# Two-layer cross-attention with a mixture of experts: order of the sparse experts' indices, additions and fetches

**Trace summary.** How to read it: one execution, slowest core, us unless ns; L and a number is a source line. 1 busy time by engine, 2 the same in 40 slices (tenths; PEclk the granted TensorE clock), 3 DMA queues, 4 the chain that set the end, 5 groups by cost and what they waited for, 6 DMA issues and landing times.

```text
span 535.9 us, 9437 instructions
## 1 busy us (share of the span) xinstructions
PE 414.2 (77%) x3403; PEld 310.5 (58%) x3403; DVE 271.8 (51%) x862; ACT 186.4 (35%) x382; POOL 217.3 (41%) x386
## 2 busy tenths in 40 slices
PE   2577989699989999898987669102589798886897
PEld 1343656466657988787987669100256565554476
DVE  3515657457634566696433212044265757864471
ACT  1343444445454444210202212101133345555532
POOL 8813123106242601057789100477832452526220
PEclk9888999899988999998997788655556769988799
DMA  8572779251000010100211221425551424300002
GB/s 255 138 233 63 214 251 250 64 138 37 15 2 2 1 40 1 40 7 21 67 40 63 90 78 35 94 51 103 93 139 22 118 57 108 77 20 1 1 21 59
DMA packets 41791, 41.68 MB, mean 78 GB/s; under 512 B 19494, under 2 KB 31797, under 8 KB 41746
## 3 DMA queue, kind: packets, MB, share of 16 engines
q1 hardware_dynamic: 37584, 37.05, 25.2%
q0 software_dynamic: 2048, 2.99, 3.1%
q10 hardware_dynamic: 2112, 1.05, 0.7%
HBM read 24.26 MB, written 18.02 MB: 79 GB/s over the span
## 4 chain that ended last, share of the span: by engine, by line
PE 52%; POOL 13%; issue 12%; DVE 7%; DMA 6%; ACT 5%; SPq 5%; POOLq 0%; ACTq 0%; DVEq 0%
PE bank L1450 7%; PE bank L1401 6%; POOL xe L627 5%; PE bank L1552 5%; PE bank L1674 4%; ACT pT L731 3%; PE bank L1419 3%; PE bank L1698 3%; PE bank L1707 3%; DMA qs<-qx 2%; PE bank L1400 2%; PE bank L1425 2%; DMA xnT_all<-xe 2%; POOL y_early L590 2%; PE bank L1546 2%
## 5 line engine op out<-in xcount | busy, mean ns | idle before, releaser
L1013 DVE TENSOR_REDUCE negmax<-bank 128x4 fp32r<-128x480 f32 x128 | 83.6, 657 | 78.7 <-PE bank L1401 78.0
L1401 PE MATMUL bank<-kd,qs 128*128 128x480 f32 x128 | 73.8, 580 | 8.2 <-issue 5.0
L731 ACT ACTIVATE pT<-bank 120x512 f32<-120x512 f32 x128 | 67.0, 598 | 25.7 <-PE bank L1425 14.5
L1552 PE MATMUL bank<-w2b,hid 128*128 128x128 f32 x512 | 62.3, 278 | 0.0
L1552 PEld LDWEIGHTS bank<-w2b,hid 128*128 128x128 f32 x512 | 60.8, 193 | 1.3
L1450 PE MATMUL bank<-pT,vb 120*18 120x128 f32 x1024 | 47.2, 310 | 16.8 <-ACT pT L731 14.1
L543 POOL COPY vb<-vals 120x128 f32<-120x128 f32 x32 | 9.3, 295 | 100.8 <-PE bank L1450 92.2
L1450 PEld LDWEIGHTS bank<-pT,vb 120*18 120x18 f32 x1024 | 25.6, 106 | 30.2 <-issue 26.7
L1319 PE MATMUL bank<-ident,xs 128*128 128x128 f32 x32 | 6.8, 351 | 44.8 <-POOL xs L509 44.8
L1401 PEld LDWEIGHTS bank<-kd,qs 128*128 128x128 f32 x128 | 28.1, 220 | 22.2 <-issue 10.9
L627 POOL DMA_INDIRECT xe<-tokens,index x32 | 33.5, 1048 | 14.4 <-issue 9.4
(11 more groups left out here) (246 smaller groups left out, 850.6 us busy)
## 6 DMA issues: line engine op xcount, KB each, us to landing
qs<-qx SPq DMA_DIRECT2D x32, 192.0 KB
kd<-kx SPq DMA_DIRECT2D x128, 45.0 KB
qx<-qh SPq DMA_DIRECT2D x16, 256.0 KB, 3.0
kx<-hid SPq DMA_DIRECT2D x3, 720.0 KB, 6.6
qx<-ql SPq DMA_DIRECT2D x8, 256.0 KB, 3.1
w1b<-in_w SPq DMA_DIRECT2D x8, 256.0 KB, 2.7
w2b<-in_w SPq DMA_DIRECT2D x8, 256.0 KB, 3.2
kx<-yo_all SPq DMA_DIRECT2D x2, 960.0 KB, 8.7
```

Source lines behind the costliest of these rows:

```text
L731: nc.scalar.activation(pT[0:S2, j, :, :], ST[j][0:S2, :].rearrange("k (g q) -> k g q", g=G), ACT.Exp, scale=SCALE).then_inc(a["probs"], 1)
L1013: V.tensor_reduce(negmax[:, g, :, MAXROW], SQ[(5 * b + g) % 2][:, 0:J * S2].rearrange("p (j k) -> p j k", j=J), X, ALU.max, negate=True).t ...
L1401: T.matmul(dst, qs[b // TT % 2][:, g, b % TT, :], kd[b % 3][:, g, :, :].rearrange("p j k -> p (j k)"), start=(l == 1), stop=True).then_inc ...
L1552: last = T.matmul(bank[s % 2][:, b * D:(b + 1) * D], hid[s % 2][:, k, b * P:(b + 1) * P], w2b[s // TG][:, k, :], start=(k == 0), stop=(k = ...
```

**Starting point.**

| | before |
|---|---|
| time, median of 3 runs | 532.58 us (531.35 to 536.87) |
| profiled execution, its time | 537.84 us |
| profiled execution, its span | 535.9 us |
| TensorE matmuls busy | 414.2 us (77%) |
| VectorE busy | 271.8 us (51%) |
| ScalarE busy | 186.4 us (35%) |
| GpSimd busy | 217.3 us (41%) |
| granted TensorE clock, mean | 0.86 |
| chain of waits 220 to 385 us: scatter xe L627 | 16.1% |
| the same: DMA xnT_all<-xe | 6.6% |

**Task.**

```python
probs = softmax(xf @ Wr)
topk_probs, topk_experts = top_k(probs, 2)
cap = ceil(t * 2 * 1.25 / 8)                     # 640 of t = 2048 rows
for e in range(8):
    gate = sum(where(topk_experts == e, topk_probs, 0))
    vals, idx = top_k(where(has, gate, -inf), cap)
    h = relu(xf[idx] @ W1[e]) @ W2[e]            # 128 -> 512 -> 128
    y = y.at[idx].add(vals[:, None] * h)
```

**Patch.** VectorE works out the row indices ahead of the activations of the first two groups of expert 2, without the sums of gates (share), which come later; TensorE turns the slots ahead of the first up projection of expert 2. The 32 early additions, two runs of 16 before, are done eight at a time with groups 0 to 3 (after the activations of groups 2 to 5). Rows of sparse experts get three buffers instead of two, the fetches of w1 and w2 are apart, with semaphores of their own, and the fetches stand in another order; the copies that round and split the up weights of experts 6 and 7 come two steps earlier.

```diff
@@ buffers of rows
-            return xnT_all[:, j % 2 * CAP:j % 2 * CAP + CAP]
+            return xnT_all[:, j % 3 * CAP:j % 3 * CAP + CAP]
@@ SyncE
+            def load_up(e):
+                p = e % 2
+                sp.wait_ge(w_split[p], e // 2)
+                sp.dma_start(w1b[p][:, :], t["w1"][e]).then_inc(ld_s[p], 16)
+
+            def load_down(e):
+                p = e % 2
+                sp.wait_ge(m_down[1], (6, 8, 9, 10)[e - 4])
+                sp.dma_start(w2b[p][:, :, :], t["w2"][e].rearrange("(k p) d -> p k d", p=P)).then_inc(ld_e[p], 16)
...
-                elif j > 1:
-                    sp.wait_ge(rows_turned, j - 1)
-                sp.dma_start(loaded(j), rows(xe, j).rearrange("p c d -> p (c d)")).then_inc(rows_in[j % 2], 16)
+                elif j > 2:
+                    sp.wait_ge(rows_turned, j - 2)
+                sp.dma_start(loaded(j), rows(xe, j).rearrange("p c d -> p (c d)")).then_inc(rows_in[j % 3], 16)
...
-            for e in range(2, 5):
+            for e in range(2, 4):
                 sp.wait_ge(m_down[1], 2 * e - 2)
                 load_expert(e, e % 2)
-            load_rows(0)
-            sp.wait_ge(m_down[1], 8)
-            load_expert(5, 1)
-            load_rows(1)
+            load_up(4)
+            load_up(5)
+            load_down(4)
+            load_up(6)
+            for j in range(3):
+                load_rows(j)
+            load_down(5)
+            load_up(7)
             for j in range(SPARSE):
                 store_rows(2 * j)
+                if j == 0:
+                    load_rows(3)
                 if j < 2:
-                    sp.wait_ge(m_down[1], 2 * TG + j + 1)
-                    load_expert(6 + j, j)
-                    load_rows(j + 2)
+                    load_down(6 + j)
                 store_rows(2 * j + 1)
@@ ScalarE
-                act.wait_ge(m_up[KT - 1], (DENSE - 2, DENSE, DENSE + 2, DENSE + 4)[j])
+                act.wait_ge(m_up[KT - 1], (DENSE - 2, DENSE - 1, DENSE, DENSE + 2)[j])
...
-                if s in (3, 5):
-                    round_weights(5 + s // 2, DENSE + s - 1)
+                if s in (1, 3):
+                    round_weights(6 + s // 2, DENSE + s + 1)
@@ VectorE
                 for n, choice in enumerate((first, rc[:, :, 0:SPARSE])):
-                    for dst, of in ((r16[:, n, :], slot[:, :, :]), (share[:, n, :], gates)):
-                        link(V.tensor_tensor(part, of, choice, ALU.mult))
-                        link(V.tensor_reduce(dst, part, X, ALU.add))
-                    link(V.tensor_scalar(index[:, n, :], r16[:, n, :], -1.0, float(ROWS), ALU.mult, ALU.add))
-                V.tensor_copy(need[:, :], before[:, :]).then_inc(slot_ready, 1)
+                    link(V.tensor_tensor(part, slot[:, :, :], choice, ALU.mult))
+                    link(V.tensor_reduce(r16[:, n, :], part, X, ALU.add))
+                V.tensor_scalar(index[:, :, :], r16[:, 0:2, :], -1.0, float(ROWS), ALU.mult, ALU.add).then_inc(slot_ready, 1)
...
+            def add_early(tg):
+                for n in range(2):
+                    add_tiles(tg, lambda b: y_early[n][:, TT * tg + b, :], lambda x_b: gate[:, x_b, n:n + 1])
...
+            slots()
             relu(1, 0)
             relu(1, 1)
-            slots()
-            add_early(0)
-            add_early(1)
+            for p in range(2):
+                dve.wait_ge(y_used[p], TG)
             add_gated(0)
+            shares()
             for s in range(2, 2 * TG):
                 relu(1, s)
+                if s < TG + 2:
+                    add_early(s - 2)
                 if s == TG + 2:
                     low_weights(4)
                 add_gated(s - 1)
...
-                if s in (3, 5):
-                    low_weights(5 + s // 2)
+                if s in (1, 3):
+                    low_weights(6 + s // 2)
@@ TensorE
-            up_group(1, 0)
             pe.wait_ge(kept_in, 3)
             T.transpose(bank[3][:, P:2 * P], slotT, ident[:, :]).then_inc(kept_turned, 1)
+            up_group(1, 0)
...
-                pe.wait_ge(rows_in[j % 2], 16 * (j // 2) + 16)
+                pe.wait_ge(rows_in[j % 3], 16 * (j // 3) + 16)
...
                 pe.wait_ge(y_used[g], 2 * TG + j)
+                pe.wait_ge(ld_e[j % 2], 64 + 16 * (j // 2) + 16)
```

More of the change, by code:

```diff
@@ L182, in build @@
         slot_ready, scattered, cleared = (sem(n) for n in ("slot_ready", "scattered", "cleared"))
-        rows_in = [sem(f"rows_in{p}") for p in range(2)]
+        rows_in = [sem(f"rows_in{p}") for p in range(3)]
+        ld_s = [sem(f"ld_s{p}") for p in range(2)]
         rows_turned, rows_high, rows_low, zeroed, c_stat = (sem(n) for n in ("rows_turned", "rows_high", "rows_low", "zeroed", "c_stat"))
@@ L252, in loaded @@
         def loaded(j):
-            return xnT_all[:, j % 2 * CAP:j % 2 * CAP + CAP]
+            return xnT_all[:, j % 3 * CAP:j % 3 * CAP + CAP]
         def high_rows(j, g):
-            return xh[:, j % 2 * CAP + PARTS[g].start * P:j % 2 * CAP + PARTS[g].stop * P]
+            return xh[:, j % 3 * CAP + PARTS[g].start * P:j % 3 * CAP + PARTS[g].stop * P]
         def low_rows(j, g):
-            return xl[:, j % 2 * CAP + PARTS[g].start * P:j % 2 * CAP + PARTS[g].stop * P]
+            return xl[:, j % 3 * CAP + PARTS[g].start * P:j % 3 * CAP + PARTS[g].stop * P]
         def there(b):
@@ L815, in round_weights @@
             def round_weights(e, ups):
-                act.wait_ge(ld_e[e % 2], 32 * (e // 2) + 32)
+                act.wait_ge(ld_s[e % 2], 16 * (e // 2) - 16)
                 act.wait_ge(m_up[KT - 1], ups)
@@ L1162, in slots @@
                 few = [P, B, SPARSE]
-                chosen, gates, first = (a[:, :, E - SPARSE:] for a in (sel, gate, sel1))
+                chosen, first = (a[:, :, E - SPARSE:] for a in (sel, sel1))
                 part = rb[:, :, 0:SPARSE]
@@ L1171, in slots, with shares @@
                 for n, choice in enumerate((first, rc[:, :, 0:SPARSE])):
-                    for dst, of in ((r16[:, n, :], slot[:, :, :]), (share[:, n, :], gates)):
-                        link(V.tensor_tensor(part, of, choice, ALU.mult))
-                        link(V.tensor_reduce(dst, part, X, ALU.add))
-                    link(V.tensor_scalar(index[:, n, :], r16[:, n, :], -1.0, float(ROWS), ALU.mult, ALU.add))
-                V.tensor_copy(need[:, :], before[:, :]).then_inc(slot_ready, 1)
+                    link(V.tensor_tensor(part, slot[:, :, :], choice, ALU.mult))
+                    link(V.tensor_reduce(r16[:, n, :], part, X, ALU.add))
+                V.tensor_scalar(index[:, :, :], r16[:, 0:2, :], -1.0, float(ROWS), ALU.mult, ALU.add).then_inc(slot_ready, 1)
+            def shares():
+                part, gates = rb[:, :, 0:SPARSE], gate[:, :, E - SPARSE:]
+                for n, choice in enumerate((sel1[:, :, E - SPARSE:], rc[:, :, 0:SPARSE])):
+                    link(V.tensor_tensor(part, gates, choice, ALU.mult))
+                    link(V.tensor_reduce(share[:, n, :], part, X, ALU.add))
             def relu(i, s):
@@ L1182, in relu, with add_tiles @@
                     V.tensor_scalar(hid[s % 2][:, k, :], bank[4 + k][:, :], 0.0, None, ALU.max).then_inc(m_relu[k], 1)
[L1184 to L1193, removed]
+            added = [0, 0]
+            def add_tiles(tg, src, factor):
+                p = tg % 2
+                if added[p]:
+                    dve.wait_ge(y_added[p], added[p])
+                for b in range(TT):
+                    x_b = TT * tg + b
+                    V.scalar_tensor_tensor(x_all[:, x_b, :], src(b), factor(x_b), x_all[:, x_b, :], ALU.mult, ALU.add).then_inc(y_added[p], 1)
+                added[p] += TT
+            def add_early(tg):
+                for n in range(2):
+                    add_tiles(tg, lambda b: y_early[n][:, TT * tg + b, :], lambda x_b: gate[:, x_b, n:n + 1])
             def add_gated(s):
-                p, tg = s % 2, s % TG
+                p, e = s % 2, 2 + s // TG
                 dve.wait_ge(m_down[p], TG + s // 2 + 1)
[L1198 to L1203, removed]
+                add_tiles(s % TG, lambda b: bank[p][:, b * D:(b + 1) * D], lambda x_b: gate[:, x_b, e:e + 1])
+                dve.wait_ge(y_added[p], added[p])
                 V.tensor_copy(need[:, :], zerocol[:, 0:1]).then_inc(y_used[p], 1)
@@ L1216, in combined @@
             def combined(tg):
-                p = tg % 2
                 dve.wait_ge(gathered[tg], 16 * 2 * TT)
                 for n in range(2):
[L1220 to L1224, removed]
+                    add_tiles(tg, lambda b: y_early[n][:, TT * tg + b, :], lambda x_b: share[:, n, x_b:x_b + 1])
+                dve.wait_ge(y_added[tg % 2], added[tg % 2])
             combine.append(combined)
```

**Predicted.** The prediction took the scatter on GpSimd, then TensorE's waits for fetched rows, to set the end: 4.6 us (scatter) + 9.6 us (waits) + 2.3 us (uninterrupted work) = 16.5 us sooner, giving 516 us, between 509 and 524 us.

**Effect.** Faster: a run takes 4.4% less time than it did.

| | before | after |
|---|---|---|
| time, median of 3 runs | 532.58 us (531.35 to 536.87) | 509.6 us (506.95 to 513.78) |
| ratio, 95% interval | | 0.956 (0.9427 to 0.9693) |
| profiled execution, its span | 535.9 us | 507.7 us |
| TensorE matmuls busy | 414.2 us | 407.0 us |
| granted TensorE clock, mean | 0.86 | 0.872 |

The kernel is faster, by 23.4 us (0.044 of 532.58). A ratio leaves out executions that fell in a slower state of the chip, so it can differ a little from the quotient of the medians. The two spans differ by 28.2 us. Part of that is no effect of the change: the gates are turned on TensorE (the matmul `bank<-ident,pT` that follows the capacity count, before anything that the change touches) at 221.74 us in the trace of before and at 218.06 us in that of after, 3.7 us apart.

A forecast was written before the change was run, and what follows sets the result against it.

The forecast's parts named there:

- The two waits of TensorE for rows of the third and fourth sparse expert: TensorE idles 4.82 and 4.74 us for rows fetched behind weights; three buffers and their own order save 9.6 us.
- The slow work behind the waits: Matmuls after a wait for rows, 24 in 3.94 against 2.84 us; uninterrupted work gives back 2.3 us over both experts.
- the forecast's clock term: The estimated 2.3 us from uninterrupted matmuls of the third and fourth sparse expert, slower after their waits for rows.
- The scatter: On GpSimd, ahead of the first row loads: with indices written earlier it starts and lands about 4.6 us earlier.
- the dense experts would finish level with the rows: Early additions eight at a time fit VectorE's idle time; TensorE finishes the dense experts some 4 us sooner.
- nothing is lost in the second attention: After stores and gather, the whole 16.5 us gain should reach the end; a loss of 24 us would end at 540 us.

**Why the prediction was right in direction and too small.**

Main cause. The kernel before let the fetch of rows for the third and the fourth sparse expert stand in one queue behind a fetch of weights that waited for a down projection. TensorE stood idle 4.8 us each time, and then ran 4 to 6 us at half of its clock (granted 0.50, that is 1.2 of 2.4 GHz). With the new fetches alone the time fell by 15.2 us (ratio 0.9715, 0.9614 to 0.9815), out of 23.4 us for the whole change (0.956), and with just the fetch of rows moved ahead of that of weights, two buffers kept, by 13.8 us (0.9741, 0.9653 to 0.9829). In the traces the sparse stage (first up projection of the first sparse expert to last down projection of the fourth) shrank from 51.3 to 34.0 us.

- Forecast: 516 us, between 509 and 524. Measured: 509.6 us, faster as said, just inside. The forecast sum was 16.5 us; the last down projection of the sparse experts ends 25.2 us sooner (89.8 against 115.1 us, counted from the turning of the gates, a matmul ahead of all that the change touches), and the time by the ratio is 23.4 us less.
- The two waits of TensorE for rows of the third and fourth sparse expert, forecast to go with 9.6 us: right. Both are gone in the changed kernel.
- The slow work behind the waits, forecast at 2.3 us: a mis-sized term. It was guessed from one group of 24 matmuls (3.94 against 2.84 us). Read over each expert from one last down projection to the next, the second takes 8.6 us after and 15.6 us before, of which 4.8 us was the wait: 2.2 us of slow work; the third and fourth take 14.5 and 22.2 us, 4.7 us of it the wait: 3.0 us. That is 5.2 us. With matmuls put into both waits of the kernel before, and the waits left as they were, the clock stayed at 1.00 and 4.4 us came back in the trace (the ratio of the whole, 0.9975 with 0.9913 to 1.0036, is too wide to show them), so idleness before the work is the cause, not the transfers. The Trainium skill says the same of the mechanism, in "TensorE: Matmul & The Clock Gate", section "HAM oscillation — how this bites in real kernels": where each tile waits for a transfer, each next tile starts at the half clock. The trace agrees, with 0.50 behind either wait and 1.00 behind both with the added matmuls.
- The start of the sparse stage was left out of the forecast's clock term. TensorE idled 2.79 and 2.49 us around the first transposes before and 0.48 and 1.35 us after; the first up matmuls took 0.52 us before and 0.34 us after, and the first expert takes 2.6 us less. No run isolated this piece, and other traces of the same code put the first up projection up to 1.3 us later; in the kernel with the new fetches alone the clock sank at the start too (0.50 from 282 to 285 us in one of its two traces, 280 to 285 us in the other) and its stage was 1.5 to 2.0 us longer than in the changed kernel.
- The scatter, forecast at 4.6 us: its start did come 4.85 us sooner. But the first up projection comes 7.9 us sooner. The scatter itself runs 1.8 us shorter (40.2 against 42.0 us from first to last instruction) since no run of sixteen additions stretches its instructions; with the indices early and the two long runs kept it took 42.4 us. Its landing took 0.7 us less and the load of rows 0.6 us more, differences that other traces show without a cause (landings of 2.20 to 4.09 us). And 1.2 us less lie between the transposes and the up projection. That last part is the weights of the second sparse expert, expert 5, whose late fetch the forecast didn't see: in all five kernels with the old order of fetches the first up projection came 6.0 to 7.2 us behind the end of the dense experts, wherever the rows stood. So the scatter did not set the start of the stage by itself, as the forecast had it.
- That the parts add up was tacitly assumed. With the old fetches kept, the early indices and the spread additions brought 2.1 us in time (0.996, 0.9912 to 1.0008), since the first up projection then stood 5.84 us behind the first transposes, for weights that the old queue fetched late (1.35 us in the changed kernel). The earlier scatter needs the new fetches to be worth its full 7.9 us at the first up projection; alone it gave 4.1 us there.
- That the dense experts would finish level with the rows: right, they end 0.5 us before them; TensorE's wait of 3.50 us for VectorE behind the long runs of additions is gone. That nothing is lost in the second attention: no loss is seen, 199.8 against 199.1 us behind the last down projection, but the other traces spread over 194.6 to 201.2 us there.

What stays open: how the 23.4 us divide exactly. In time the parts give 15.2 and 2.1 us and 6 us are left for their working together, with intervals of about 5 us each; in the traces they give 16 to 18 and 6.2 us at the last down projection, and 1 to 3 us are left.

**What to carry to other kernels.**

In a queue that issues in program order, look at each wait in it for what stands behind: a fetch that is ready must not sit behind one that waits for compute; here one line moved ahead of two others was worth 13.8 us. Price a wait of TensorE with the slow work behind it, read from the end of one tile to the end of the next and not from one group: 9.6 us of waits cost another 5.2 us. And when an input comes sooner, check that every other operand of the same instruction, also through a third engine's program order, comes sooner too.

**What the runs showed of the hardware.**

- The low clock outlasts the idleness: in the kernel before, the wait began at 299 us and the clock was still 1.00 until 301 us, 0.72 from 301 to 302 us, and 0.50 from 302 to 308 us; the last four of these were full of matmuls. So the larger part of the slow stretch lies in the work and not in the wait. With 20 matmuls whose result nobody reads put into each wait it stayed at 1.00.
- One indirect scatter instruction on GpSimd comes every 1.28 us (0.97 us and 0.30 us of issue). Beside a run of sixteen VectorE additions, each with two tensors in on-chip memory, single ones took 1.53, 2.57 and 2.85 us; beside runs of four at most 1.13 us in the changed kernel. The Trainium skill states, in "GPSIMD Engine Reference", section "1. Specifications", that GpSimd shares its interfaces to that memory with VectorE and that instructions with two inputs there contend. The traces agree as far as the long runs go; that other scatters beside the same kind of addition kept their 0.97 us, they show as well.
